# Slot numbers spread by products, and expert outputs moved between partitions by transfers, in a two-layer attention and expert kernel

**Profile.** How to read it: one execution, slowest core, us unless ns; L and a number is a source line. 1 busy time by engine, 2 the same in 40 slices (tenths; PEclk the granted TensorE clock), 3 DMA queues, 4 the chain that set the end, 5 groups by cost and what they waited for, 6 DMA issues and landing times. The chain is left out here.

```text
span 850.0 us, 24247 instructions
## 1 busy us (share of the span) xinstructions
PE 661.9 (78%) x8082; PEld 568.2 (67%) x8097; DVE 623.4 (73%) x1731; ACT 531.0 (62%) x1064; POOL 363.2 (43%) x427
## 2 busy tenths in 40 slices
PE   5679999999859748999999950577848144999887
PEld 3358999999749647999999940355638011777665
DVE  7966777777676845888888843477656498899987
ACT  4756666777624766888888840343523198888853
POOL 6345555555453017888886007778226000000000
PEclk9989999999855987999999985887965555999989
DMA  8796779994043403333334111222000300000012
GB/s 205 101 129 113 113 109 110 110 110 57 0 115 89 133 14 81 102 92 95 104 89 64 34 54 49 71 60 69 22 1 0 103 3 1 1 0 0 0 33 68
DMA packets 78410, 57.46 MB, mean 68 GB/s; under 512 B 13824, under 2 KB 73632, under 8 KB 78208
## 3 DMA queue, kind: packets, MB, share of 16 engines
q1 hardware_dynamic: 71360, 42.65, 28.2%
q0 software_dynamic: 5824, 13.51, 6.5%
q10 hardware_dynamic: 1152, 0.33, 0.2%
HBM read 26.10 MB, written 9.39 MB: 42 GB/s over the span
## 5 line engine op out<-in xcount | busy, mean ns | idle before, releaser
L902 POOL DMA_INDIRECT part_xs<-rows_dram,part_source x78 | 82.5, 1058 | 67.8 <-DVEq L1148 45.5
L402 POOL TENSOR_TENSOR front_split<-front_probs,front_split 128x512 bf16<-128x512 f32 x64 | 72.9, 1158 | 82.0 <-ACT front_probs L661 82.0
L1393 POOL DMA_INDIRECT attend_rows<-ys_dram,build_slot x64 | 63.8, 997 | 63.2 <-POOLq L117 44.7
L1301 ACT ACTIVATE experts_gated<-experts_g_ps,build_gb 102x256 f32<-102x256 f32 x156 | 64.9, 466 | 26.1 <-PE experts_g_ps L1273 25.5
L1334 DVE SCALAR_TENSOR_TENSOR experts_z<-experts_u_ps,build_ub,experts_gated 102x256 f32<-102x256 f32 x156 | 67.6, 477 | 15.0 <-issue 8.0
L1285 PE MATMUL experts_y_ps<-part_WD,experts_hh 102*128 x936 | 63.9, 222 | 7.3 <-issue 5.2
L1273 PE MATMUL experts_g_ps<-experts_xt,part_WG 128*102 128x256 bf16 x468 | 65.4, 277 | 0.2 <-DVE experts_xt L1320 0.2
L1285 PEld LDWEIGHTS experts_y_ps<-part_WD,experts_hh 102*128 102x128 bf16 x936 | 56.9, 98 | 12.7 <-issue 9.6
L1273 PE MATMUL experts_u_ps<-experts_xt,part_WU 128*102 128x256 bf16 x468 | 64.6, 275 | 0.0
L1326 DVE TENSOR_TENSOR experts_hh<-experts_hidden,experts_hh 102x512 bf16<-102x512 f32 x78 | 58.5, 787 | 1.7 <-ACT experts_hidden L1310 1.4
L658 ACT ACTIVATE front_split<-front_st 128x512 bf16<-128x512 f32 x64 | 38.5, 601 | 28.9 <-PE front_st L522 28.9
(11 more groups left out here) (318 smaller groups left out, 1779.3 us busy)
## 6 DMA issues: line engine op xcount, KB each, us to landing
front_K<-front_k_planes SPq DMA_DIRECT2D x96, 128.0 KB, 4.6
front_Q<-front_q_planes SPq DMA_DIRECT2D x96, 64.0 KB, 4.3
ys_dram<-experts_ys SPq DMA_DIRECT2D x39, 128.0 KB
experts_w<-in_L_ffn_w_dram POOLq DMA_DIRECT2D x16, 256.0 KB, 3.5
front_scores<-in_ctx_dram SPq DMA_DIRECT2D x8, 256.0 KB, 5.3
build_X<-in_x_dram SPq DMA_DIRECT2D x8, 256.0 KB, 5.4
rows_dram<-build_XHL SPq DMA_DIRECT2D x8, 256.0 KB, 2.3
attend_cg<-build_ctxT SPq DMA_DIRECT2D x8, 256.0 KB, 2.3
```

The source lines that it names most:

```text
L402: pool.tensor_tensor(by_half(split[w][:, 1, :], part), by_bank(probs[:, part, :]), by_half(split[w][:, 0, :], part), ALU.subtract).then_in ...
L902: pool.indirect_dma_start(T.xs[q % AHEAD][:, s, :], None, T.rows_dram[:, :], bass.IndirectOffsetOnAxis(ap=T.source[:, b:b + 1].bitcast(U32 ...
L1301: last = act.activation(gated[j][:, c * ST:(c + 1) * ST], g_ps[j][0:R0, c * ST:(c + 1) * ST], ACT.Identity, bias=one(T.gb[:, ds(e, 1), j * ...
L1393: pool.indirect_dma_start(rows[g % 2][:, t, k, :], None, T.ys_dram[:, :], bass.IndirectOffsetOnAxis(ap=T.slot[:, k, g * G + t:g * G + t + ...
```

**Old kernel.**

- median of three runs: 852.5 us
- the profiled execution: 851.98 us
- its span: 850.0 us
- PE (TensorE) busy: 661.9 us, 78% of the span
- DVE (VectorE) busy: 623.4 us, 73%
- ACT (ScalarE) busy: 531.0 us, 62%
- POOL (GpSimd) busy: 363.2 us, 43%

**Computes.**

```python
def _L1_ffn_ref(x, gate_w, w1, w2):            # x: [64, 64, 128]
    n, t, d = x.shape
    e = gate_w.shape[0]                        # 8 experts
    k = int(EXPERT_CAPACITY * t / e)           # 16 tokens for each expert
    scores = jnp.einsum('ntd,ed->nte', x, gate_w)
    probs = jax.nn.softmax(scores, axis=-1)
    g, m = jax.lax.top_k(probs.transpose(0, 2, 1), k)
    batch_idx = jnp.arange(n)[:, None, None]
    xin = x[batch_idx, m]
    h = jnp.einsum('nekd,edf->nekf', xin, w1)
    h = jax.nn.gelu(h, approximate=False)
    h = jnp.einsum('nekf,efd->nekd', h, w2)
    out_tok = g[..., None] * h
    out = jnp.zeros((n, t, d), dtype=x.dtype).at[batch_idx, m].add(out_tok)
    return out
...
x = x + _L0_xattn_ref(_layernorm(x), ctx_1024, ctx_1024, ...)
x = x + _L0_ffn_ref(_layernorm(x), ...)
x = x + _L1_xattn_ref(ctx_1024, ctx_1024, _layernorm(x), ...)
x = x + _L1_ffn_ref(_layernorm(x), L1_ffn_gate_w, L1_ffn_w1, L1_ffn_w2)
```

**Modification.** The numbers no longer go through DRAM to be broadcast. `chosen` holds them with the batch's offset, and in each gather round eight products with a stationary column of the identity, repeated over 128 columns, spread them to all partitions in PSUM, where `pick` is compared. A round takes tiles r and r + 16, and `XG` is written in runs of 32 elements. After each expert step four transfers, 64 in all, carry the step's part of `Y` to `YT`, in which the partitions hold 32 slots of each of four experts for one tile; so a tile has 256 slots in two halves. `YT` lies in the room of `XHL` and `ctxT`. The one-hot matrices are built after the last step by eight instructions, and each tile takes four products of 128 columns, with high and low added up in PSUM. The gather loop, the adds and the stores are written out instead of looped.

```diff
...
                 sp.wait_ge(cols_ready, 1)
-                send(T.eight_dram, T.in_eight)
-                send(T.gain_dram, T.gain)
-                sp.dma_start(T.pair_row[:, first:], T.pair_dram[first:].partition_broadcast(P)).then_inc(T.rest_loaded, 16)
-                sp.wait_ge(loaded, 16)
+                cols = T.cols_dram.rearrange("(e b k q n) -> q b k e n", e=E // 2, b=2, k=CAP, q=2)
+                gain = T.gain_dram.rearrange("(q p b k e) -> q b k p e", q=2, p=16, b=2, k=CAP)
+                for q in range(2):
+                    for b in range(2):
+                        r = (q * 2 + b) * CAP
+                        sp.dma_start(cols[q, b, :, :, :], T.in_pair[r:r + CAP, :].rearrange("k (e n) -> k e n", e=E // 2))\
+                            .then_inc(T.sent, 16)
+                        sp.dma_start(gain[q, b, :, :, :], T.gain[r:r + CAP, :].rearrange("k (p e) -> k p e", e=E))\
+                            .then_inc(T.sent, 16)
...
+                dve.tensor_tensor(T.chosen[:, :], where_f[:, :, :].rearrange("p s k -> p (s k)"), batch_f[:, :], ALU.add)
 
                 dve.wait_ge(back, 1)
-                dve.tensor_scalar(in_pair[:, :], i_ps[:, :], b2[:, 0:1], None, ALU.add).then_inc(pair_ready, 1)
-                chain(dve.scalar_tensor_tensor(T.in_eight[:, :], i_ps[:, :], b2[:, 0:1],
-                                               in4[:, :, :].rearrange("p t e -> p (t e)"), ALU.add, ALU.add))
+                dve.tensor_scalar(T.in_pair[:, :].rearrange("p (e t h) -> p t h e", e=E // 2, h=2),
+                                  i_ps[:, :].rearrange("p (t h e) -> p t h e", h=2, e=E // 2), b2[:, 0:1], None, ALU.add)
                 chain(dve.tensor_copy(T.gain[:, :], v_ps[:, :]))
...
+        YT = [T.XHL[:, :, :, :], T.ctxT[:, :].bitcast(BF16).rearrange("p (n h d) -> p n h d", n=TILES, h=2)]
+        place = a.sb("place", [P, TILES, HALVES, P], BF16)
         pick = [a.sb(f"pick{v}", [P, 4 * P], BF16) for v in range(4)]
...
+        sums = [bank[i] for i in (0, 1, 2, 3, 6, 7, 4, 5)]
...
+        PAIRS = TILES // 2
+
+        def gathered(r, h):
+
+            return bank[2 * (r % 3) + h][:, :].rearrange("p (q e n) -> p q e n", q=2, e=E)
+
+        def columns(r, h):
+
+            return XG[h][:, :, :, :].rearrange("p e (q r b) k -> p r q e (b k)", q=2, r=PAIRS)[:, r]
...
-                sp.wait_ge(T.sent, 12 * 16)
-                for d, dst in ((T.gain_dram, gain_col), (T.eight_dram, eight_col)):
-                    sp.dma_start(dst[:, :, :], d.rearrange("(g q e) -> q g e", q=P, e=E)).then_inc(cols_in, 16)
-
-                def body(g):
+                sp.wait_ge(T.sent, 8 * 16)
+                sp.dma_start(gain_col[:, :, :], T.gain_dram.rearrange("(g q e) -> q g e", q=P, e=E)).then_inc(gain_in, 16)
+                sp.dma_start(column[:, :, :], T.cols_dram.rearrange("(q t h) -> q t h", q=P, h=HALVES)).then_inc(col_in, 16)
+                for e in range(E):
+                    half, rows = e // 4, slice(32 * (e % 4), 32 * (e % 4) + 32)
+                    for j in range(2):
+                        sp.wait_ge(y_low, 2 * e + j + 1)
+                        for t in range(G):
+                            to = YT[half][rows, 16 * j:16 * j + 16, :, :].rearrange("p (g t) h d -> p t g (h d)", t=G)
+                            sp.dma_start(to[:, t], Y[32 * t:32 * t + 32, 4 * j:4 * j + 4, e, :, :].rearrange("p g h d -> p g (h d)"))\
+                                .then_inc(moved[half], 16)
+                for g in range(GROUPS):
                     sp.wait_ge(x_done, g + 1)
-                    sp.dma_start(out_d[:, ds(g * G, G), :], T.X[:, ds(g * G, G), :]).then_inc(stored, 16)
-                rounds(sp, GROUPS, body)
+                    sp.dma_start(out_d[:, g * G:(g + 1) * G, :], T.X[:, g * G:(g + 1) * G, :]).then_inc(stored, 16)
                 sp.wait_ge(stored, 16 * GROUPS)
 
             @block.tensor
             def _(pe):
-                def gather(r, v):
+                def spread(r):
+
+                    at_least(pe, picked, r - 1)
+                    for e in range(E):
+                        n = r * E + e
+                        last = pe.matmul(bank[6 + r % 2][:, e * 64:(e + 1) * 64], T.identB[:, n:n + 1].to_broadcast([P, P]),
+                                         T.chosen[:, :], start=True, stop=True)
+                    last.then_inc(spread_done, 1)
+
+                def gather(r):
                     pe.wait_ge(picked, r + 1)
-                    at_least(pe, g_high, r - 3)
-                    at_least(pe, g_low, r - 3)
+                    at_least(pe, g_high, r - 2)
+                    at_least(pe, g_low, r - 2)
+                    by_pair = pick[r % 4][:, :].rearrange("p (e q n) -> p q e n", e=E, q=2)
                     for h in range(2):
-                        for t in range(2):
-                            last = pe.matmul(bank[2 * v + h][:, t * 2 * P:(t + 1) * 2 * P],
-                                             T.XHL[:, ds(2 * r + t, 1), h, :].rearrange("p a d -> p (a d)"),
-                                             pick[v][:, t * 2 * P:(t + 1) * 2 * P], start=True, stop=True)
+                        for q in range(2):
+                            last = pe.matmul(gathered(r, h)[:, q, :, :], T.XHL[:, q * PAIRS + r, h, :], by_pair[:, q, :, :],
+                                             start=True, stop=True)
                     last.then_inc(g_done, 1)
-                gathers(pe, gather, 0)
+                spread(0)
+                for r in range(PAIRS):
+                    if r + 1 < PAIRS:
+                        spread(r + 1)
+                    gather(r)
...
+                pe.wait_ge(gelu_ready, C1 * STEPS)
+
+                def scatter(g, half):
+
+                    if half == 0:
+                        pe.wait_ge(placed, g + 1)
+                    if half == 0 and g == GROUPS - 2:
+                        pe.wait_ge(y_low, STEPS)
+                    for t in range(G):
+                        for h in range(2):
+                            n = g * G + t
+                            last = pe.matmul(sums[g][:, t * D:(t + 1) * D], place[:, n, half, :], YT[half][:, n, h, :],
+                                             start=(half == 0 and t == 0 and h == 0), stop=(half == 1 and h == 1),
+                                             skip_group_check=True)
+                    if half:
+                        last.then_inc(sum_done, 1)
+                pe.wait_ge(moved[0], 16 * G * E)
+                for g in range(GROUPS - 2):
+                    scatter(g, 0)
+                pe.wait_ge(moved[1], 16 * G * E)
+                for g in range(GROUPS - 2, GROUPS):
+                    scatter(g, 0)
+                for g in range(GROUPS):
+                    scatter(g, 1)
 
             @block.scalar
             def _(act):
-                def gather(r, v):
+                for r in range(PAIRS):
                     act.wait_ge(g_done, r + 1)
-                    act.copy(XG[0][:, :, ds(4 * r, 4), :].rearrange("p e b k -> p b k e"), gathered(v, 0)).then_inc(g_high, 1)
-                gathers(act, gather, 0)
+                    act.copy(columns(r, 0), gathered(r, 0)).then_inc(g_high, 1)
...
             @block.vector
             def _(dve):
-                def gather(r, v):
-                    if not isinstance(r, int) or r < TILES // 2:
-                        if isinstance(r, int) and r == 3:
-                            dve.wait_ge(T.rest_loaded, 16)
+                for r in range(PAIRS + 1):
+                    if r < PAIRS:
+                        dve.wait_ge(spread_done, r + 1)
                         at_least(dve, g_done, r - 3)
...
+                        dve.tensor_scalar(pick[r % 4][:, :], bank[6 + r % 2][:, :], T.iotaP[:, 0:1], None, ALU.is_equal)\
+                            .then_inc(picked, 1)
+                    if r > 0:
+                        dve.wait_ge(g_done, r)
+                        dve.tensor_copy(columns(r - 1, 1), gathered(r - 1, 1)).then_inc(g_low, 1)
+
+                dve.wait_ge(gain_in, 16)
 
                 def step(s, e, j):
 
...
                 steps(dve, step, 2)
 
...
+                dve.wait_ge(col_in, 16)
+                for g in range(GROUPS):
+                    tiles = slice(g * G, (g + 1) * G)
+                    dve.tensor_tensor(place[:, tiles, :, :],
+                                      T.iotaB[:, 0:P].unsqueeze(1).unsqueeze(1).to_broadcast([P, G, HALVES, P]),
+                                      column[:, tiles, :].unsqueeze(3).to_broadcast([P, G, HALVES, P]), ALU.is_equal)\
+                        .then_inc(placed, 1)
+                for g in range(GROUPS):
+                    dve.wait_ge(sum_done, g + 1)
+                    x = T.X[:, g * G:(g + 1) * G, :]
+                    dve.tensor_tensor(x, sums[g].rearrange("p (t d) -> p t d", t=G), x, ALU.add).then_inc(x_done, 1)
```

(97 more changed lines are left out.)

**Predicted.** Three last-layer stretches were taken to bound what changes: slot numbers through DRAM, the gather's PSUM copies, the final sums; expert steps, TensorE-bound, stay untouched. 852.5 less 9, 10 and 18 gives 815 us, range 806 to 827.

**Outcome.** Faster: a run takes 5.0% less time than it did.

The kernel takes 809.34 us, the median of four runs (807.95 to 811.14), against 852.09 us for the kernel before on the same chip: a ratio of 0.9496, 95% interval 0.9472 to 0.952, so 43 us less. The profiled execution took 807.95 us, its span 806.0 us.

What follows compares the result with a forecast made beforehand.

Steps and rivals of the forecast that it cites:

- the hand-over: Slot numbers to all partitions: the 6.83 us return trip goes, first gather product at about 672.5 us, 9 us earlier.
- the gather: Copies out of PSUM at 0.69 us instead of 2.42; 16 rounds of 1.6 us plus 1.5, about 27 us, 10 saved.
- the final sums: Last stretch: 11 us of builds, 1 of products, eight adds of 0.69, a 2.6 us store; 20 us for 38, 18 saved.
- The transfers: 64 beside the expert steps, 0.45 us each to issue, four per 5.9 us step; the last four land inside the 11 us.
- the strongest way to the other side: Transfers go one after another at 3.2 us each, 205 us from 724 on; kernel about 940 us; chance of slower 0.03.

**Why the prediction was right, and in which steps it was wrong.**

The forecast was 815 us, range 806 to 827, and 809.3 us was measured, against 852.1 us for the kernel before on the same chip. Three terms were forecast: 9 us from the hand-over of the slot numbers, 10 from the gather, 18 from the final sums. By the traces they gave 4.4, 22.4 and 17.3 us. The first two were cut at the wrong place, which moves 5.9 us from the gather to the hand-over and leaves their sum alone: each of the two is wrong, and the total hides it. The rest of the miss is in the rounds of the gather, 6.8 us, and in a first product 1.5 us earlier than forecast.

**Main cause.** The gather, from its first product to the first up product of the experts, fell from 42.7 to 20.3 us, half of what the change gave, because the copies from PSUM into `XG` now write runs of 32 neighbouring elements: 0.68 us a copy on VectorE in place of 2.42. With only the old order put back, in which neighbours lie 2 KB apart, a copy took 2.41 us, the gather 46.4 us and the kernel 837.05 us. The Trainium skill offers a reason on its page "Advanced Engine Details and Errata", section "Memory Cachelines": SBUF is served in lines of 16 bytes, and an access that goes to another line each time is slowed. The traces agree in direction, at 3.5 times the duration for 2-byte elements 2 KB apart; that the lines are the reason was not measured by itself.

**The hand-over: wrong.** It was put at 9 us, as the return trip from DRAM going away, from a first gather product at 681.16 us to one at 672.5. The product at 681.16 is the thirteenth; the first started at 675.24 us, on the first part of the load, and in the changed kernel it starts at 670.97. The stretch from the transpose of the gains to the first gather product fell from 11.1 to 6.6 us, 4.4 us. Nor is it the spread products that gave it: with the numbers sent through DRAM in one transfer of 128-byte rows, and no spread products, the stretch was 7.1 us and the kernel took 805.96 us, 5.6% below the kernel before (the changed kernel is 5.0% below it, on another chip). The old trip was slow in its sending: from the first of four sends in 16-byte pieces to the first load took 4.6 us, with the one transfer 1.5. The return itself was not what the first product waited for: that load had landed at 673.4 us, and the first compare began at 674.83, after SyncE's last issue. Whether the size of the pieces or the number of sends made the sending slow stays open.

**The gather: right in its mechanism, wrong in size.** That the copies bound the old gather and that their new order shortens it was right. It was put at 10 us, and 22.4 us came. Some 6 us of that is the same misreading, since the old gather lasted 42.7 us and not 36.8. The rest is the round: 16 rounds of 1.6 us and 1.5 more were expected, 27.1 us, and 20.3 were measured, about 1.26 for a round. VectorE's compare and copy (740 ns and 682 ns) overlap a little and fit into 1.26 us, and TensorE got its full clock after about four rounds. At 0.50 a round took 1.28 us, so half clock hardly cost anything; the 1.9 us expected of TensorE there were too much by half.

**The final sums: right in their sum, 17.3 us for the 18 forecast, by terms that offset each other.** The sweep of builds took 9.2 us (11 expected), the adds 4.9 (5.5), but from the end of the last add to the end of the span it took 5.8 us (800.2 to 806.0) and not 2.6: the adds now follow one another 0.6 us apart, where a group took 4.0 us before. The stores behind them are issued 0.84 us apart (796.0 to 801.9, seven steps). So the last is issued 1.7 us after the last add, and a store lands in 3.6 us (median) where it took 2.3. The reason given was thin, too. The old sums stood at two limits of nearly one height, for each group of four tiles 32 products of 0.116 us on TensorE (3.7 us) and six builds and two adds on VectorE (4.0 us): in the kernel before, halving the columns of the products alone saved 6.5 us, quartering the width of the builds alone (in six of the eight groups) 1.6 us, both together 10 us, and then the alternation of adds, builds and products held a group at 3.0 us. The change lowers all three: 64 builds of 512 columns become 8 of 1,024, 256 products of 256 columns become 128 of 128, and a group has one add in place of two. How the 17.3 us divide between them beyond those 10 was not run.

**The transfers: right.** They were put at nothing, as they run beside the expert steps; the strongest way to the other side was that they would not fit there. The steps took 93.8 us before and after, and without any transfer the kernel took 808.22 us and its final stretch 21.0 us in place of 20.9. An issue took 0.60 us (median), not 0.45, which four to a step of 5.9 us bear easily. The transfers landed in 2.1 us (median). The Trainium skill's page "DMA: Bandwidth & Descriptors", section "Anatomy of one DMA — SWDGE (gpsimd) path", gives a fit for transfers issued by GpSimd: about 2.0 us fixed plus the bytes at 436 GB/s, for 64 KB an estimate of 2.15 us. These are issued by SyncE, and their 2.1 us is near it.

**What to carry to other kernels.**

Ask of a slow copy in which order it writes before asking which engine is loaded: two 512-element copies of the same type and size took 2.42 and 0.68 us, and the order alone was worth 26 us here. The chain of waits shows what was released last, not what began first, so take the start of a stage from the timeline. Where two engines stand at nearly the same height, relieving one shows little (1.6 us for the builds, 6.5 for the products) and relieving both shows more (10 us); count both before a change is judged by one of them.

**What the runs showed of the hardware that was not expected.**

- A VectorE compare from SBUF in bf16 took 0.34 us for 512 elements, from PSUM in f32 0.74 us. With it a round of the gather took 0.86 us at full clock when the numbers lay in SBUF, and 1.26 when they lay in PSUM. That is why moving the numbers by products gains nothing over a trip through DRAM with a short send, though the second load of that trip holds the gather up by 2.7 us.
- The last 48 down products ran at a mean granted clock of 0.72 in the changed kernel (777 to 783 us) and took 4.48 us; with the numbers through DRAM they ran at 1.00 and took 2.85. It is not the change that decides it: of four executions with the same code up to there (the kernel before, and that kernel with narrower products, with shorter builds and with both in the final sums), two took 2.85 us and two 4.48 and 4.33. In the 4 us before them TensorE was busy for 1.86 us at a clock of 1.00 both in the changed kernel and with the numbers through DRAM. So a difference of 1.6 us between two traces of this kernel can be this alone; what decides it stays open.

```profile
773.00:777.00 4.00, 2.66 (x47) 2.47 (x44) 3.75 (x11) 2.84 (x5) 0.00 (x0) 1.00 0.34 66
777.00:783.00 6.00, 4.47 (x48) 4.32 (x48) 3.61 (x13) 0.00 (x0) 0.00 (x0) 0.72 0.33 63
```

- Products whose output goes to every eighth element of a PSUM bank are slower: eight spread products, at a granted clock of 0.50, took 1.06 us in that order and 0.63 us with neighbouring outputs.
